# A Kronecker product and the gated scan after it, merged into one stage

### What does this kernel compute?

```python
# layer 1, second half: every row of 4096 hidden values (8 steps of one sequence) picks 2 of 64 experts
logits = h @ W_down.T; vals, idx = top_k(logits, 2); probs = softmax(vals)
Y = einsum('nkoi,nij,nkpj->nkop', A[idx], h.reshape(-1, 64, 64), B[idx])   # A, B: 32 x 64
x = x + einsum('nkop,nk->nop', Y, probs) * scale + bias

# layer 2, recurrence over T for each sequence
f = sigmoid(x @ W_f.T + b_f); i = sigmoid(x @ W_i.T + b_i)
s = f + i + 1e-8
info = i / s * (x @ W_h.T + b_h)
logc = cumsum(log(f / s + 1e-8))                    # over T
scaling = exp(logc[last] - [0, logc[:-1]])
hidden = cumsum(scaling * info) + exp(logc) * cond
# layer 2, second half: the expert of the largest router logit, a gated MLP of 352 hidden values
```

### What was edited?

One function, `down_scan`, takes the place of `kron_down` and `gated_scan`. The turns now go through all four blocks of 8 steps of 16 sequences before the next 16 (`first_row`), so that a tile of 16 sequences is complete after every fourth turn; its scan is done by all engines in pieces between the later turns (`ready(s, lag)` says which tile's piece belongs to step s). The turns are written out with constant offsets, and TensorE reads the gathered tables in place. The masking is gone: ScalarE copies the second product from PSUM (`pys`), and the folding is sixteen small products of 32 columns with a masked folding matrix in place of four products of 128 columns. The scan's arrays lie in space that is free by then. Layer 2's expert weights are loaded at the start of the expert stage. The slots are cleared from one 128 x 128 block of zeros.

```diff
-def kron_down(nc, K, zero, x, GA, GB, prob, H):
+def down_scan(nc, K, x, hid, d, cond, rw, GA, GB, prob, H, work, rows, by_slot):
+    C = TILE // T
+    TURNS = Turns.COUNT
+    W = 4 * BPT
     with Memory(nc, "down") as m:
         hs = m.sb("hs", [P, 2, 2 * BPT, E64])
         vs = m.sb("vs", [P, 2, 4 * BPT, 32])
+        pys = m.sb("pys", [P, 2, 32 * BPT])
         pv, py, pr = m.ps("pv", [P, 2, BANK]), m.ps("py", [P, 2, BANK]), m.ps("pr", [P, 2, BANK])
+        pre = m.ps("pre", [P, 2, BANK])
+        w, b = m.sb("w", [P, 3, P]), m.sb("b", [P, 3])
+        keep, still, blank = m.sb("keep", [P, C, T]), m.sb("still", [P, C, T]), m.sb("blank", [P, P])
+        total = m.sb("total", [P, N, T])
+        f, i_, cand, both = (work[:, 2 * k:2 * k + 2, :].rearrange("p a c -> p (a c)").rearrange("p (n t) -> p n t", t=T) for k in range(4))
+        till = rows[:].rearrange("p (n t) -> p n t", t=T)
+        s_hs, s_pv, s_vs, s_py, s_pys, s_pr, s_y = (m.sem(k) for k in ("hs", "pv", "vs", "py", "pys", "pr", "y"))
+        s_w, s_zero, s_keep, s_pre, s_act, s_both, s_info, s_log, s_scan, s_exp, s_grown = (
+            m.sem(k) for k in ("w", "zero", "keep", "pre", "act", "both", "info", "log", "scan", "exp", "grown"))
         block = m.block()
+        part = lambda s: (s % TB, s // TB)
+        first_row = lambda s: s % TB * (TURNS // TB) + s // TB
+        tile_of = lambda a, k: a[:, k * C:(k + 1) * C, :]
+        flat = lambda a, k: tile_of(a, k).rearrange("p n t -> p (n t)")
+        back = lambda a: a[:, ::-1]
+        def ready(s, lag):
+            k, rest = divmod(s - lag - TB, TB)
+            return k if rest == 3 and 0 <= k < NT else None
+        END = TURNS + 3
+        @block.sync
+        def _(sp):
+            sp.dma_start(w[:], d["l2_w"]).then_inc(s_w, 16)
+            sp.dma_start(b[:], d["l2_b"]).then_inc(s_w, 16)
+            sp.dma_start(rw[:], d["r2_w"]).then_inc(s_w, 16)
+            sp.wait_ge(s_keep, 5)
+            sp.dma_start(by_slot.rearrange("(j p) f -> p j f", p=P), blank[:].rearrange("p (o f) -> p o f", o=1)
+                         .to_broadcast([P, SLOT_TILES, P])).then_inc(s_zero, 16)
+            sp.wait_ge(s_zero, 16)
         @block.gpsimd
         def _(pool):
+            for s in range(END + 8):
+                if s < TURNS:
+                    if s >= 2:
+                        pool.wait_ge(s_pv, s - 1)
+                    at = first_row(s) * 2 * BPT
                     nc.gpsimd.tensor_tensor(
+                        hs[:, s % 2, :, :], H[:, :, at:at + 2 * BPT].rearrange("p o w -> p w o"),
+                        K["zero"][:].rearrange("p (w o) -> p w o", w=1).to_broadcast([P, 2 * BPT, E64]), ALU.add).then_inc(s_hs, 1)
+                if s == 1:
+                    pool.memset(keep[:], 1.0).then_inc(s_keep, 1)
+                    pool.memset(still[:], 1.0).then_inc(s_keep, 1)
+                    pool.memset(blank[:], 0.0).then_inc(s_keep, 1)
+                    pool.wait_ge(s_keep, 3)
+                    pool.memset(keep[:, :, 0:1], 0.0).then_inc(s_keep, 1)
+                    pool.memset(still[:, :, T - 1:T], 0.0).then_inc(s_keep, 1)
+                k = ready(s, 3)
+                if k is not None:
+                    pool.wait_ge(s_act, 3 * k + 3)
+                    nc.gpsimd.tensor_tensor(flat(cand, k), flat(cand, k), flat(i_, k), ALU.mult).then_inc(s_info, 1)
+                k = ready(s, 6)
+                if k is not None:
+                    pool.wait_ge(s_exp, 2 * k + 2)
+                    nc.gpsimd.tensor_tensor(tile_of(total, k), tile_of(total, k), cond[:, k * C:(k + 1) * C]
+                                            .rearrange("p (n o) -> p n o", o=1).to_broadcast([P, C, T]), ALU.mult).then_inc(s_grown, 1)
         @block.tensor
         def _(pe):
+            def project(k, g):
+                u = 3 * k + g
+                if u >= 2:
+                    pe.wait_ge(s_act, u - 1)
+                nc.tensor.matmul(pre[:, u % 2, :], w[:, g, :], x[:, :, k * C:(k + 1) * C], start=True, stop=True).then_inc(s_pre, 1)
+            def fold(v):
+                pe.wait_ge(s_pys, v + 1)
+                if v >= 2:
+                    pe.wait_ge(s_y, v - 1)
+                cols = pys[:, v % 2, :].rearrange("p (b t c) -> p b t c", t=8, c=4)
+                for c in range(4):
+                    out = pr[c * 32:(c + 1) * 32, v % 2, 0:32 * BPT].rearrange("p (b n t) -> p b n t", n=4, t=8)
+                    for n in range(4):
+                        last = nc.tensor.matmul(out[:, :, n, :], K["foldn"][:, 32 * n:32 * (n + 1)], cols[:, :, :, c],
+                                                start=True, stop=True, skip_group_check=True)
+                last.then_inc(s_pr, 1)
+            def products_v(s):
+                pe.wait_ge(s_hs, s + 1)
+                if s >= 2:
+                    pe.wait_ge(s_vs, s - 1)
+                at = first_row(s) * W
+                for b_ in range(2 * BPT):
+                    for n in range(2):
+                        half = slice(E64 * n, E64 * (n + 1))
+                        last = nc.tensor.matmul(pv[half, s % 2, b_ * E64:(b_ + 1) * E64], hs[half, s % 2, b_, :],
+                                                GA[half, at + 2 * b_:at + 2 * b_ + 2, :].rearrange("p c o -> p (c o)"),
                                                 start=True, stop=True)
+                last.then_inc(s_pv, 1)
+            def products_y(v):
+                pe.wait_ge(s_vs, v + 1)
+                if v >= 2:
+                    pe.wait_ge(s_pys, v - 1)
+                at = first_row(v) * W
+                for b_ in range(BPT):
+                    for n in range(2):
+                        for q in range(2):
+                            half = slice(E64 * q, E64 * (q + 1))
+                            to = E64 * n + 32 * q
+                            for k in range(2):
+                                u = 4 * b_ + 2 * n + k
+                                last = nc.tensor.matmul(py[to:to + 32, v % 2, b_ * 32:(b_ + 1) * 32], vs[half, v % 2, u, :],
+                                                        GB[half, at + u, :], start=(k == 0), stop=(k == 1))
+                last.then_inc(s_py, 1)
+            for s in range(END + 2):
+                if 0 <= s - 3 < TURNS:
+                    fold(s - 3)
+                if s < TURNS:
+                    products_v(s)
+                if 0 <= s - 1 < TURNS:
+                    products_y(s - 1)
+                k = ready(s, 0)
+                if k is not None:
+                    if k == 0:
+                        pe.wait_ge(s_w, 48)
+                    pe.wait_ge(s_y, TB * (k + 1))
+                    project(k, 0)
+                    project(k, 1)
+                k = ready(s, 1)
+                if k is not None:
+                    project(k, 2)
         @block.vector
         def _(dve):
+            link = K["dve_chain"].on(dve)
+            flat_keep, flat_still = (a[:].rearrange("p n t -> p (n t)") for a in (keep, still))
+            tt, stt, scan = nc.vector.tensor_tensor, nc.vector.scalar_tensor_tensor, nc.vector.tensor_tensor_scan
+            def weigh(s):
+                dve.wait_ge(s_pv, s + 1)
+                if s >= 2:
+                    dve.wait_ge(s_py, s - 1)
+                at = first_row(s) * W
+                tt(vs[:, s % 2, :, :], pv[:, s % 2, :].rearrange("p (w o) -> p w o", w=W),
+                   prob[:, at:at + W].rearrange("p (k o) -> p k o", o=1).to_broadcast([P, W, 32]), ALU.mult).then_inc(s_vs, 1)
+            def add(v):
+                dve.wait_ge(s_pr, v + 1)
+                tb, ng = part(v)
+                xs = x[:, tb * 8:(tb + 1) * 8, ng * C:(ng + 1) * C].rearrange("p t n -> p n t")
+                tt(xs, xs, pr[:, v % 2, 0:32 * BPT].rearrange("p (n t) -> p n t", t=8), ALU.add).then_inc(s_y, 1)
+            for s in range(END + 7):
+                if 0 <= s - 3 < TURNS:
+                    add(s - 3)
+                if s < TURNS:
+                    weigh(s)
+                k = ready(s, 1)
+                if k is not None:
+                    dve.wait_ge(s_act, 3 * k + 2)
+                    stt(flat(both, k), flat(f, k), 1e-8, flat(i_, k), ALU.add, ALU.add).then_inc(s_both, 1)
+                    dve.wait_ge(s_both, 2 * k + 1)
+                    stt(flat(f, k), flat(both, k), 1e-8, flat(f, k), ALU.mult, ALU.add).then_inc(s_both, 1)
+                k = ready(s, 2)
+                if k is not None:
+                    if k == 0:
+                        dve.wait_ge(s_keep, 5)
+                    dve.wait_ge(s_log, 2 * k + 2)
+                    link(tt(flat(f, k), flat(f, k), flat(both, k), ALU.subtract))
+                    scan(back(flat(till, k)), back(flat_still), back(flat(f, k)), 0.0, ALU.mult, ALU.add).then_inc(s_scan, 1)
+                k = ready(s, 3)
+                if k is not None:
+                    dve.wait_ge(s_scan, 3 * k + 1)
```

(169 more changed lines are left out.)

23 lines of the change are left out of this document (7 added, 16 removed).

### What did one profiled run look like?

The page is one execution under the profiler, slowest core; times in us unless marked ns, Lnnn a source line. Parts: engine busy times, 40 slices in busy tenths (PEclk is TensorE's granted clock), DMA queues, the critical chain, the costliest instruction groups (busy, mean ns, idle before and its releaser), DMA issues. The chain is left out here.

```text
span 828.5 us, 18495 instructions
## 1 busy us (share of the span) xinstructions
PE 655.1 (79%) x7451; PEld 490.1 (59%) x7451; DVE 459.6 (55%) x955; ACT 368.0 (44%) x690; POOL 275.5 (33%) x396
## 2 busy tenths in 40 slices
PE   4999799999999835479997777505099857999988
PEld 2566577777777625468887655205068746656554
DVE  3566878887966634554415555593033223564664
ACT  2767677877877522533324532711024311222232
POOL 5899619696910000043400342521720070000000
PEclk9999999999999966979998899855589976799999
DMA  6540071231000001030000000803221110303215
GB/s 212 138 128 1 15 209 36 65 89 52 1 1 1 1 11 25 6 113 1 0 2 8 2 2 1 299 0 105 69 53 36 35 49 3 99 22 88 76 58 123
DMA packets 28675, 46.24 MB, mean 56 GB/s; under 512 B 4320, under 2 KB 15584, under 8 KB 27968
## 3 DMA queue, kind: packets, MB, share of 16 engines
q1 hardware_dynamic: 27584, 43.22, 18.4%
q0 software_dynamic: 1024, 2.10, 0.9%
HBM read 40.06 MB, written 5.25 MB: 55 GB/s over the span
## 5 line engine op out<-in xcount | busy, mean ns | idle before, releaser
L541 DVE TENSOR_TENSOR front_hlo<-front_a,front_hhi 128x512 fp32r<-128x512 f32 x144 | 114.1, 794 | 52.9 <-ACT front_hhi L448 51.6
L441 ACT ACTIVATE front_a<-front_up,front_b 128x512 f32<-128x512 f32 x144 | 98.9, 688 | 34.7 <-PE front_up L296 28.0
L448 ACT CAST front_hhi<-front_a 128x512 fp32r<-128x512 f32 x144 | 88.0, 611 | 0.0
L294 PE MATMUL front_y<-front_hhi,front_whi 128*128 128x512 f32 x144 | 59.4, 412 | 7.4 <-DVE front_hlo L541 7.2
L294 PE MATMUL front_up<-front_thi,front_whi 128*128 128x512 f32 x144 | 63.3, 440 | 2.1 <-DVE front_tlo L496 2.1
L295 PE MATMUL front_up<-front_tlo,front_whi 128*128 128x512 f32 x144 | 58.0, 403 | 0.0
L296 PE MATMUL front_up<-front_thi,front_wlo 128*128 128x512 f32 x144 | 57.9, 402 | 0.0
L296 PE MATMUL front_y<-front_hhi,front_wlo 128*128 128x512 f32 x144 | 57.2, 397 | 0.0
L295 PE MATMUL front_y<-front_hlo,front_whi 128*128 128x512 f32 x144 | 57.1, 397 | 0.0
L980 POOL TENSOR_TENSOR down_hs<-kron_H,zero 128x512 f32<-128x512 f32 x16 | 21.1, 1324 | 76.0 <-SPq L62 52.4
L1655 PE MATMUL back_y<-back_hb,sorted_ew 128*128 128x512 f32 x80 | 41.6, 606 | 2.5 <-DVE back_hb L1837 2.5
(11 more groups left out here) (320 smaller groups left out, 1580.3 us busy)
## 6 DMA issues: line engine op xcount, KB each, us to landing
front_gate<-gate_rows SPq DMA_DIRECT2D x8, 1024.0 KB, 15.3
back_gate<-gate_rows SPq DMA_DIRECT2D x8, 1024.0 KB, 11.7
front_raw<-in_e_w SPq DMA_DIRECT2D x9, 512.0 KB, 4.5
sorted_w<-in_e_wp SPq DMA_DIRECT2D x8, 544.0 KB, 7.5
front_raw<-in_k_tab SPq DMA_DIRECT2D x4, 1024.0 KB, 4.8
kdn_wdown<-in_k_wdown SPq DMA_DIRECT2D x1, 2048.0 KB, 8.8
by_slot<-sorted_empty SPq DMA_DIRECT2D x1, 1472.0 KB, 14.7
from_slot<-sorted_yT SPq DMA_DIRECT2D x5, 256.0 KB, 2.3
```

The lines of the kernel that those rows point to most:

```text
L294: nc.tensor.matmul(out, left[0], right[0], start=start, stop=False)
L441: nc.scalar.activation(a[:, u % 3, :], up[:, u % 3, :], ACT.Gelu_apprx_tanh, bias=b1[:, u % UNITS:u % UNITS + 1]).then_inc(s_act, 1)
L448: nc.scalar.copy(hhi[:, u % 3, :], a[:, u % 3, :]).then_inc(s_hi, 1)
L541: tt(hlo[:, u % 3, :], a[:, u % 3, :], hhi[:, u % 3, :].bitcast(F32), ALU.subtract).then_inc(s_lo, 1)
```

### How long did it take before?

| | |
|---|---|
| time before, median of 3 runs | 832.96 us (831.21 to 836.25) |
| the profiled execution, its time | 830.31 us |
| its span | 828.5 us |
| TensorE busy | 655.1 us (79%) |
| VectorE busy | 459.6 us (55%) |
| ScalarE busy | 368.0 us (44%) |
| GpSimd busy | 275.5 us (33%) |
| second Kronecker product, first operation to last | 463.8 to 517.9 us |
| gated scan | 518.1 to 561.1 us |
| first operation of the expert stage | 561.4 us |
| first expert product there | 603.7 us |

### What did the forecast say?

It took TensorE to set the turns and VectorE's scan work to bound the merged stage: 24 + 44 + 4 + 8 = 80 us in place of 97, 17 us less. Forecast 816 us, range 807 to 826.

### Faster or slower?

The edit hardly moved the run time (-0.42%).

The changed kernel takes 831.38 us (median of 20 runs, 825.45 to 837.34) where the kernel before takes 834.10 us in the same comparison. The ratio is 0.9958, 95% interval 0.994 to 0.9976: by the ratio 3.5 us faster, where 17 us were forecast.

The account below looks back on a forecast made before the run.

Parts of the forecast that it names:

- the first seven steps: Turns before the first scan tile is ready: as before, 7 x 3.2 us and a start of 2 us, 24 us.
- 56 us for all that follows: After the first seven steps: 44 us of VectorE work, 4 us stretching, 8 us for interlocking steps and last tile's chain.
- a turn takes TensorE 3.2 us: Second Kronecker product: the first seven turns keep their old pace, counted as 7 x 3.2 us.
- VectorE limits the mixed steps: Merged turns and scan: VectorE's 34.3 us of scan and about 10 us of weighing and adding count, 44 us.
- TensorE keeps its three products: Kronecker turns: TensorE's work stays three products a turn, while masking (11 us) leaves VectorE and table copies leave ScalarE.
- The clearing of the slots: Zeroing of the slots beside the merged stage: claimed to be still hidden, with no time added.
- set the turns: Kronecker turns before the change: one every 3.30 us, set by TensorE with 42.67 of 52.80 us its work.
- the 48 us that the prediction had with its stretching: VectorE after the first seven steps: 44 us of work, plus 4 us as SBUF additions stretch beside GpSimd.
- The way to the other side: ScalarE's three table changes per tile make twelve mixed steps 5.3 us, not 3.8; about 834 us; no separate chance given.
- The late fetch of the expert weights: Expert weights fetched after the scan, first needed some 40 us later: claimed to cost nothing.

### Why was the prediction wrong?

It said faster, and it was faster, by 3.5 us and not by 17. It added up 24 us for the first seven steps, before the first tile is complete, and 56 us for all that follows. Measured were 31.3 and 61.2 us, together 92.5 in place of 80. The step that failed first is "the first seven steps are as before", and with it the assumption that a turn takes TensorE 3.2 us. The second is that VectorE limits the mixed steps, in which turns and pieces of the scan alternate.

- **Main cause: the turns themselves became 14 us longer.** With all scan work moved out from between them and the rest of the change kept, the sixteen turns take 68.2 us (first GpSimd copy to last fold), where the kernel before needed 54.1 us.
- **Why they became longer: the code is fetched.** Before, turns 4 to 15 were a loop of the program, and from 480 to 515 us one instruction packet moved. Now they are written out, with 256 products and weight loads a turn on TensorE in place of 208 (the rows have each product of the program twice), and about one packet of 16 KB moves per turn. A turn came every 3.16 us before. With the scan work moved out it came every 3.94 us, and TensorE stopped in most turns for nothing that the profile shows; where it did not stop, the same turn took 3.12 us. The 0.78 us more are 8.6 us over the eleven turns measured, and one longer stop of 3.9 us in the third turn comes on top (an estimate, 12.5 of the 14.1 us). The stops go with the number of instructions: 252 products and weight loads lie between two of them, in turns of 256 and, with the four wide folding products and the masking put back, in turns of 208.
- **A shorter fold did not bring this back.** The prediction said that TensorE keeps its three products. The third, the fold, went from 0.65 to 1.33 us a turn, 11 us in all, because of the order of its sixteen small products: four in a row wrote to the same column group. With the four groups taken in turn it took 0.67 us, but the stage became only 4.4 us shorter, since the stops grew from 7.4 to 12.0 us. With the zeros for the table by slot sent late as well, the first turns came every 3.84 to 3.97 us, with a stop of 0.9 to 1.3 us in each. In both of these runs the mixed steps took 36.4 to 36.8 us in place of 40.5, so about 4 us of the stage are the fold's. The kernel's own time moved by 1.0 us only with the new order alone, so that figure is uncertain.
- **The clearing of the slots.** The prediction called it hidden. No engine waited for it, but it held TensorE's code up for 4.0 us in the third turn. Sent after the turns, it left 1.2 us of that stop, and the stage fell from 92.5 to 88.4 us.
- **TensorE did not set the turns before.** The prediction read that from 42.67 us of work in 52.80 us. But TensorE stood idle for 0.5 to 0.9 us before nearly every fold, and with the same 208 products and weight loads a turn took 2.43 us in the new function where no code was late. The fetch took the place of waits that the change had removed.
- **VectorE was taken as the limit of the mixed steps, and was not.** It has 29.84 us of work in their 40.5 us; TensorE has 38.97 us, with the long fold and the projections in it, stops for 1.5 us and waits for no engine. VectorE's work from the first projection on was 44.5 us (29.84 + 14.62), below the 48 us that the prediction had with its stretching, and still the 56 us became 61.2: 40.5 us of TensorE, then 20.7 us in which VectorE is busy for 14.62.
- **The merging was right.** In the changed kernel the turns with the scan's pieces between them take 71.6 us in place of 68.2, and what is left after them is 20.7 us in place of a scan of 43.3 us: 22.6 us are hidden for 3.4 us. With the merging alone taken out, the stage took 118.3 us in place of 92.5. It had to pay for the longer turns first, and 3.5 us were left.
- **The way to the other side came in part.** The prediction's rival was that ScalarE's table changes, 1.28 us each, hold up every mixed step. In the mixed steps of the changed kernel TensorE never waits for ScalarE. After the last fold VectorE does wait for it three times, 1.5 to 2.3 us each, and each time ScalarE had just changed its table. With the last addition and the last tile's gates put first, that rest took 21.1 us, and the stage was 92.4 us. That the time came close to the rival's 834 us is no sign for its mechanism.
- **The late fetch of the expert weights** cost nothing that stands out: 43.1 us from the first router product to the first expert product in place of 42.3.

A merged stage with its turns in a loop was not tried, so the share of the fetch in the 14 us is an estimate. Nor were the wide folding products and the late clearing together.

### What carries over to other kernels?

Before a loop is written out, count the instructions of a pass on its engine and look at the instruction queue: an engine whose products take 13 to 42 ns each, as here, can run faster than its code arrives. Replacing four wide products by sixteen narrow ones costs 48 instructions a turn here even when both take 0.65 us, and narrow ones should go round the column groups. A large DMA that nobody waits for can still stand before code.

### What did the runs show of the hardware?

- Written-out TensorE code arrived at about 15 ns per instruction (256 per 3.84 to 3.97 us; 3.4 to 3.6 us in one trace), while `down_py` took 0.85 us for its 64 products and 64 weight loads, under 7 ns each. The Trainium skill, "Runtime: NRT & Kernel Launch", section "Instruction fetch mechanics", holds that the fetch is hidden behind the rate of issue, and prefers unrolled code to branches. Here the measurement differs: the stops were 4 to 12 us in sixteen turns, and the loop of the kernel before fetched next to nothing.
- An instruction packet itself took about 1.2 us (an estimate: 1.9% of 16 engines over 56 us, shared by 14 packets), much less than the time between two of them. What fills the rest is not shown.
- While 1.5 MB moved in packets of 512 B (8.0 us), TensorE stopped for 3.8 to 4.3 us at one block of code; without them it stopped for 1.05 and 1.18 us.
- Sixteen products of 128x32 on 32 columns took 1.33 us with four in a row on one column group, and 0.67 us in turn over the four groups.
- A part of a chain that was started earlier only moved the wait: the last projection began 2.8 us earlier after the last fold (0.5 in place of 3.3 us), and the stage ended no earlier (92.4 in place of 92.5 us).
